# One matmul with ones for the bias and attention terms, and 20 products per body from body 18

### What does this kernel compute?

```python
mask = (seq != 0).astype(jnp.float32)
item_emb = lut[seq]                       # (1024, 200, 128)
u = item_emb @ s_w + s_b                  # to (1024, 4, 200, 128)
capsule_b = jnp.zeros((b, K, s))
for _ in range(3):
    capsule_b = jnp.where(m == 0, -10000.0, capsule_b)
    c = softmax(capsule_b, axis=1)
    sv = jnp.einsum('bks,bksd->bkd', c, u)
    v = squash(sv)
    capsule_b = capsule_b + jnp.einsum('bksd,bkd->bks', u, v)
att = jnp.einsum('bd,bkd->bk', lut[seq[:, -1]], v)
w = softmax(att, axis=-1)
final = jnp.einsum('bk,bkd->bd', w, v)
score = final @ emb_table.T               # (1024, 100000) float32
```

### Which lines change?

The bias term and the attention term are both written to one SBUF tile, `terms`, as products, and one matmul with a matrix of ones sums them over the partitions into PSUM. VectorE then picks each partition's own quadrant of the bias term with `blk` and two reductions, in place of two matmuls. The emb_t tiles fall from three to two, and the ring of table pieces grows from 9 to 12. The number of products per body stays 19 in bodies 10 to 17 and is 20 from body 18 on; `PASSES` is laid out anew. On VectorE the attention's end and the next mask move behind the shares.

```diff
-EMBS, EMB_TS, LASTS = 4, 3, 4
+EMBS, EMB_TS, LASTS = 4, 2, 4
-RING, STAGES = 9, 8
-FIRST_SCORE = 10
-FILL = (1, 2, 2, 8, 2, 4)
+RING, STAGES = 12, 8
+FILLS = (
+    (10, (1, 2, 2, 8, 2, 4)),
+    (18, (1, 2, 2, 8, 2, 5)),
+)
 PASSES = (
     ((0,), 0, 76),
     ((0, 1), 76, 98),
...
-    ((5, 6, 7), 76, 98),
-    ((6, 7), 33, 58),
-    ((7,), 0, 10),
-    ((7,), 58, 70),
+    ((4, 5, 6, 7), 6, 36),
+    ((4, 5, 6, 7), 76, 80),
+    ((6, 7), 49, 76),
+    ((7,), 0, 6),
+    ((7,), 36, 49),
+    ((7,), 80, 98),
 )
@@ tensor, body
-                    done = nc.tensor.matmul(row_out, v_sb[i % 2][:, 0:2, :, :]..., bias_sb[:, :], start=True, stop=True)
-                if lane2(i):
-                    pe.wait_ge(prod_ready, i - 1)
-                    done = nc.tensor.matmul(att_out, ones[:, :], att[:, :, :], start=True, stop=True)
-                done.then_inc(rows_done, 1)
+                pe.wait_ge(terms_ready, i + 1)
+                nc.tensor.matmul(terms_out, ones[:, :], terms[:, :], start=True, stop=True).then_inc(terms_done, 1)
...
-                    pe.wait_ge(bm_ready, i + 1)
-                    nc.tensor.matmul(beta_out[:, 0:4, :], to_quad, bm[:, 0:4, :], start=True, stop=False,
-                                     skip_group_check=True)
-                    nc.tensor.matmul(beta_out[:, 4, :], to_24, bm[:, 4, :], start=False, stop=True,
-                                     skip_group_check=True).then_inc(beta_done, 1)
@@ vector, capsules
+                dve.wait_ge(v_ready, i + 1)
                 if lane2(i):
                     dve.wait_ge(last_taken, i - 1)
-                    tt(att[:, :, :], v[:, 2, :, :], last_t..., ALU.mult).then_inc(prod_ready, 1)
+                    tt(terms[:, SK * LX:K * XS]..., v[:, 2, :, :], last_t..., ALU.mult)
+                tt(terms[:, 0:SK * LX]..., v[:, 0:2, :, :],
+                   bias_sb[:, :].unsqueeze(1).unsqueeze(3).to_broadcast([P, 2, K, LX]), ALU.mult).then_inc(terms_ready, 1)
@@ vector, take_back
-                    tt(bm..., row_out..., spread..., ALU.mult).then_inc(bm_ready, 1)
+                    step(tt(own_quad[:, :, :, :].rearrange("p r c j -> p c j r"), bias_out,
+                            blk.unsqueeze(1).unsqueeze(3).to_broadcast([P, SK, QUADS, 4]), ALU.mult))
+                    step(nc.vector.tensor_reduce(beta[:, 0:4, :]..., own_quad..., AX.X, ALU.add))
+                    step(tt(beta24[:, :, :], beta[:, 0:4, :]..., in24..., ALU.mult))
+                    nc.vector.tensor_reduce(beta[:, 4, :], beta24[:, :, :], AX.X, ALU.add)
@@ vector, order
                 take_back(i)
+                if routed(i):
+                    shares(i)
                 if lane2(i):
                     attend(i)
-                if routed(i):
-                    next_mask(i)
-                    shares(i)
+                if routed(i + 1):
+                    next_mask(i + 1)
```

More of the change, by code:

```diff
@@ L47 @@
 NPIECE = -(-ITEMS // PIECE)
-RING, STAGES = 9, 8
-FIRST_SCORE = 10
-FILL = (1, 2, 2, 8, 2, 4)
+RING, STAGES = 12, 8
+GAPS = 6
+FILLS = (
+    (10, (1, 2, 2, 8, 2, 4)),
+    (18, (1, 2, 2, 8, 2, 5)),
+)
 EXP_AT = 2
@@ L56, with gaps_of @@
     ((0, 1), 76, 98),
[L57 to L69, removed]
-    ((5, 6, 7), 76, 98),
-    ((6, 7), 33, 58),
-    ((7,), 0, 10),
-    ((7,), 58, 70),
-)
-PER_BODY = sum(FILL)
-IN_BODIES = (BODIES - FIRST_SCORE) * PER_BODY
+    ((1,), 0, 36),
+    ((1, 2), 36, 76),
+    ((2, 3), 0, 36),
+    ((2, 3), 76, 80),
+    ((2, 3, 4), 80, 98),
+    ((3, 4), 36, 49),
+    ((3, 4, 5), 49, 76),
+    ((5, 6), 36, 49),
+    ((5, 6), 80, 98),
+    ((4, 5, 6), 0, 6),
+    ((4, 5, 6, 7), 6, 36),
[4 more added lines that the diff above has]
+    ((7,), 80, 98),
+)
+def gaps_of(i):
+    return next((gaps for first, gaps in reversed(FILLS) if i >= first), (0,) * GAPS)
+START_OF_BODY = [0]
+for body_of_start in range(BODIES):
+    START_OF_BODY.append(START_OF_BODY[-1] + sum(gaps_of(body_of_start)))
+IN_BODIES = START_OF_BODY[-1]
 def items(q):
@@ L131, in tables @@
     pick[four, 0, four] = SEQ / K
[L133 to L139, removed]
     parts = [np.eye(P, dtype=np.float32), blk, in24, blk24.reshape(P, -1), blk / K, blk24.reshape(P, -1) / K,
-             pick.reshape(P, -1), spread.reshape(P, -1), to_quad, to_24]
+             pick.reshape(P, -1)]
     return np.concatenate([np.asarray(a, np.float32) for a in parts], axis=1)
-WIDTHS = (P, 4, 4, 16, 4, 16, K * XS, 5 * SK, P, P)
+WIDTHS = (P, 4, 4, 16, 4, 16, K * XS)
 def build(nc, index, table, table_t, w, w_t, bias, bias_rows, consts, out):
@@ L179, in build @@
         q_pads = sb("q_pads", [P, 2 * (GROUP * SK + K)])
-        bm = sb("bm", [P, 5, SK])
+        terms = sb("terms", [P, XS * K])
+        own_quad = sb("own_quad", [P, 4, SK, QUADS])
+        beta = sb("beta", [P, 5, SK])
+        beta24 = sb("beta24", [P, SK, 4])
         lt = sb("lt", [P, TILES, QROWS])
@@ L193, in build @@
         last_t = [sb(f"last_t{b}", [P, GROUP]) for b in range(LASTS)]
-        att = sb("att", [P, K, GROUP])
         att_top = sb("att_top", [P, GROUP])
@@ L207, in build @@
         part = [const[:, int(a):int(b)] for a, b in zip(edges[:-1], edges[1:])]
-        ident, blk, in24, blk24, quarter, quarter24, pick, spread, to_quad, to_24 = part
+        ident, blk, in24, blk24, quarter, quarter24, pick = part
         blk24 = blk24.rearrange("p (r j) -> p r j", j=4)
@@ L211, in build @@
         pick = pick.rearrange("p (y k x) -> p y k x", y=3, k=K)
-        spread = spread.rearrange("p (r y k) -> p r y k", r=5, k=K)
         qpad = q_pads[:, 0:2 * GROUP * SK].rearrange("p (y x c) -> p y x c", y=2, c=SK)
@@ L231, in build @@
         norm_out = b_ps[:, 0:K * XS]
-        row_out = b_ps[:, 0:K]
-        att_out = b_ps[:, 64:64 + K * GROUP].rearrange("p (k x) -> p k x", k=K)
-        beta_out = b_ps[:, 256:256 + 5 * SK].rearrange("p (r y) -> p r y", y=SK)
+        terms_out = b_ps[:, 0:K * XS]
+        bias_out = terms_out[:, 0:SK * LX].rearrange("p (c j r) -> p c j r", j=QUADS, r=4)
+        att_out = terms_out[:, SK * LX:K * XS].rearrange("p (k x) -> p k x", k=K)
         loaded = sem("loaded")
@@ L252, in build @@
         q_done = sem("q_done")
-        rows_done = sem("rows_done")
-        prod_ready = sem("prod_ready")
+        terms_ready = sem("terms_ready")
+        terms_done = sem("terms_done")
         q_ready = sem("q_ready")
-        bm_ready = sem("bm_ready")
-        beta_done = sem("beta_done")
         l_done = [sem(f"l_done{u}") for u in range(2)]
@@ L290, in fills @@
         def fills(i, n):
[L292 to L295, removed]
+            first = START_OF_BODY[i] + sum(gaps_of(i)[:n])
+            return range(first, first + gaps_of(i)[n])
         def last_gap(i, c):
-            n = fills(i, len(FILL) - 1)
+            n = fills(i, GAPS - 1)
             return n[len(n) * c // FRONT_LATE:len(n) * (c + 1) // FRONT_LATE]
@@ L476, in body @@
                     done.then_inc(q_done, 1)
-                    done = nc.tensor.matmul(row_out, v_sb[i % 2][:, 0:2, :, :].rearrange("p y k x -> p (y k x)"), bias_sb[:, :], start=True, stop=True)
-                if lane2(i):
-                    pe.wait_ge(prod_ready, i - 1)
-                    done = nc.tensor.matmul(att_out, ones[:, :], att[:, :, :], start=True, stop=True)
-                done.then_inc(rows_done, 1)
+                pe.wait_ge(terms_ready, i + 1)
+                nc.tensor.matmul(terms_out, ones[:, :], terms[:, :], start=True, stop=True).then_inc(terms_done, 1)
                 gap(i, 4)
@@ L542, in copy_front @@
                     if f >= LASTS:
-                        act.wait_ge(prod_ready, f - LASTS + 1)
+                        act.wait_ge(terms_ready, f - LASTS + 3)
                     nc.scalar.activation(
@@ L587, in tt @@
                 return nc.vector.tensor_tensor(o, a, b, op)
-            for t in (mask[:, :, :], cpad[:, :, :, :], q_pads[:, :], v_sb[0][:, :, :, :], v_sb[1][:, :, :, :],
+            for t in (mask[:, :, :], terms[:, :], cpad[:, :, :, :], q_pads[:, :], v_sb[0][:, :, :, :], v_sb[1][:, :, :, :],
                       a_ps[:, :], b_ps[:, :], l_ps[:, :, :]):
@@ L639, in capsules @@
                 tt(v[:, 1, :, :], v[:, 1, :, :], old[:, 0, :, :], ALU.add).then_inc(v_ready, 1)
+                dve.wait_ge(v_ready, i + 1)
                 if lane2(i):
                     dve.wait_ge(last_taken, i - 1)
-                    tt(att[:, :, :], v[:, 2, :, :], last_t[(i - 2) % LASTS][:, :].unsqueeze(1)
-                       .to_broadcast([P, K, GROUP]), ALU.mult).then_inc(prod_ready, 1)
+                    tt(terms[:, SK * LX:K * XS].rearrange("p (k x) -> p k x", k=K), v[:, 2, :, :],
+                       last_t[(i - 2) % LASTS][:, :].unsqueeze(1).to_broadcast([P, K, GROUP]), ALU.mult)
+                tt(terms[:, 0:SK * LX].rearrange("p (y k x) -> p y k x", y=2, k=K), v[:, 0:2, :, :],
+                   bias_sb[:, :].unsqueeze(1).unsqueeze(3).to_broadcast([P, 2, K, LX]), ALU.mult).then_inc(terms_ready, 1)
```

(18 more changed lines are left out.)

### What does the profiler show before the change?

One profiled execution on the slowest core, in us unless ns is written; L12 is line 12 of the kernel. 1 busy time (PEld: TensorE's weight loads), 2 busy tenths in 40 slices (PEclk: granted clock), 3 DMA queues, 4 the chain that ended last, 5 costly groups with the idle time before them and its releaser, 6 DMA issues.

```text
span 2602.8 us, 55597 instructions
## 1 busy us (share of the span) xinstructions
PE 2421.0 (93%) x22570; PEld 1382.2 (53%) x22570; DVE 1034.8 (40%) x3272; ACT 1178.8 (45%) x2210; POOL 1524.9 (59%) x1609
## 2 busy tenths in 40 slices
PE   3666679999999999999999999999999999999998
PEld 2445555655665566566666566656666543333332
DVE  2444444444444455554445455445445520000000
ACT  1111124444444444444444444444444456666665
POOL 7777777777777777777777777777777000000000
PEclk9777789999999999999999999999999999999999
DMA  4111159998889888878887777777777689999999
GB/s 149 53 53 54 54 199 355 354 368 321 286 297 360 321 296 292 293 276 283 295 291 279 261 257 260 268 260 256 268 244 254 227 321 341 352 352 369 362 413 398
DMA packets 219213, 715.47 MB, mean 275 GB/s; under 512 B 44496, under 2 KB 44624, under 8 KB 218960
## 3 DMA queue, kind: packets, MB, share of 16 engines
q1 hardware_dynamic: 167760, 606.97, 62.9%
q0 software_dynamic: 51200, 104.96, 13.2%
HBM read 302.15 MB, written 409.60 MB: 273 GB/s over the span
## 4 chain that ended last, share of the span: by engine, by line
PE 83%; POOL 11%; issue 4%; DMA 1%; DVE 0%; ACT 0%; SPq 0%; ACTq 0%
PE sc_ps L360 54%; POOL emb L345 11%; PE et_ps L376 6%; PE l_ps L417 6%; PE a_ps L401 6%; PE a_ps L386 3%; PE a_ps L462 2%; PE a_ps L474 2%; PE a_ps L405 1%; PE a_ps L459 1%; PE b_ps L491 1%; PE b_ps L468 1%; PE b_ps L480 1%; DMA tab<-table_t 1%; PE a_ps L390 0%
## 5 line engine op out<-in xcount | busy, mean ns | idle before, releaser
L345 POOL DMA_INDIRECT emb<-table,idx x1600 | 1524.0, 952 | 488.8 <-issue 487.4
L360 PE MATMUL sc_ps<-tab,final_t 128*128 128x512 f32 x3136 | 1514.5, 608 | 5.3 <-ACT stage L520 4.9
L520 ACT ACTIVATE stage<-sc_ps 128x512 f32<-128x512 f32 x1568 | 931.6, 595 | 908.2 <-PE sc_ps L360 904.8
L360 PEld LDWEIGHTS sc_ps<-tab,final_t 128*128 128x128 f32 x3136 | 514.8, 189 | 651.5 <-ACT stage L520 402.3
L536 ACT ACTIVATE emb_t<-et_ps 128x512 f32<-128x512 f32 (+1 forms) x448 | 242.8, 548 | 366.3 <-PE et_ps L376 366.3
L376 PEld LDWEIGHTS et_ps<-const,emb 128*128 128x128 f32 x1600 | 193.7, 142 | 211.5 <-issue 190.0
L376 PE MATMUL et_ps<-const,emb 128*128 128x128 f32 x1600 | 253.0, 278 | 47.0 <-DMA emb<-table,idx 28.7
L401 PE MATMUL a_ps<-emb,cpad 128*32 128x129 f32 x6144 | 201.6, 277 | 13.4 <-issue 12.4
L417 PE MATMUL l_ps<-emb_t,q_pads 128*8 128x192 f32 x4096 | 204.5, 343 | 0.0
L401 PEld LDWEIGHTS a_ps<-emb,cpad 128*32 128x32 f32 x6144 | 177.4, 112 | 19.5 <-issue 15.9
L598 DVE COPY sums<-a_ps 128x260 f32<-128x260 f32 x66 | 28.3, 428 | 367.7 <-PE a_ps L405 328.8
(11 more groups left out here) (80 smaller groups left out, 1407.4 us busy)
## 6 DMA issues: line engine op xcount, KB each, us to landing
scores<-stage SPq DMA_DIRECT2D x776, 512.0 KB
tab<-table_t SPq DMA_DIRECT2D x371, 512.0 KB
emb<-table,idx POOLq DMA_INDIRECT x1600, 4.4
scores<-stage SPq DMA_DIRECT2D x8, 336.0 KB
tab<-table_t SPq DMA_DIRECT2D x3, 336.0 KB
idx<-index SPq DMA_DIRECT2D x1, 787.5 KB, 4.5
const<-consts SPq DMA_DIRECT2D x1, 330.0 KB, 5.1
w_sb<-w SPq DMA_DIRECT2D x1, 256.0 KB, 5.3
```

The lines of the kernel that those rows point to most:

```text
L345: pool.indirect_dma_start(emb[b][:, t, 0:HID], None, table, bass.IndirectOffsetOnAxis(ap=idx[:, f, t:t + 1], axis=0),).then_inc(gathered[b ...
L360: nc.tensor.matmul(sc_ps[n % 2][:, 0:cols(q, c)], final_t[:, m * P:(m + 1) * P], tab[u % RING][:, c * COLS:c * COLS + cols(q, c)], start=T ...
L520: nc.scalar.activation(stage[store % STAGES][:, c * COLS:c * COLS + cols(q, c)], sc_ps[n % 2][:, 0:cols(q, c)], ACT.Copy).then_inc(copied, 1)
```

### What were the times without the change?

| | before |
|---|---|
| median of 3 runs | 2611.22 us (2608.36 to 2616.97) |
| the profiled execution | 2604.58 us, its span 2602.8 us |
| TensorE busy | 2421.0 us (93%) |
| ScalarE / VectorE busy | 1178.8 us (45%) / 1034.8 us (40%) |
| GpSimd gathers, 1600 | 1524.0 us busy, 488.8 us idle before them, 487.4 of it issue |
| start of one body's sums and of the next one's | 1500.89 us, 1532.14 us |
| DMA share, 400 to 800 / 800 to 1200 / 1600 to 2000 us | 0.91 / 0.84 / 0.76 |
| DMA share and rate, 2200 us to the end | 0.99, 374 GB/s |
| VectorE's wait for the sums, 800 to 2000 us | 176.5 us in 36 waits |

### What happened to the run time?

Run time went down by 1.5%.

The kernel after takes 2573.45 us (median of 4 runs, 2571.33 to 2577.97), the kernel before in the same session 2614.09 us (4 runs, 2608.36 to 2618.16). The ratio is 0.9848, with a 95% interval from 0.9823 to 0.9874: faster by 1.5%. The profiled executions span 2569.5 us after and 2602.8 us before, 33.3 us less; the comparison of the medians gives 40.6 us, since the profiled execution of the kernel before was 9.5 us under its median (2604.58 us) and that of the kernel after 2.1 us under its own (2571.33 us).

What follows compares the result with a forecast made beforehand. The prediction took TensorE to bound the kernel from about 420 to 2090 us, with GpSimd close behind. Its terms, -37 + 4 + 41 - 45 + 6 = -31 us, gave 2580 us, within 2565 to 2601 us.

Steps and rivals of the forecast that it cites:

- TensorE set the pace at 31.25 us a body: From about 420 to 2090 us: TensorE busy about 99%, one body per 31.25 us; GpSimd's 25 gathers make 31.3 us.
- 0.68 us less per body: In each body: four small TensorE steps of 1.01 us go, one 192-column matmul of 0.33 us comes.
- A product more, 0.86 us: In the bodies from body 18: one product more each, 48 x 0.86 = 41 us more.
- 4 us held back by the gathers in bodies 10 to 17: Around bodies 10 to 17: gathers would hold a faster TensorE, giving back 4 us of the 37 us saved.
- pricing the matmul at 37 us: In some 55 bodies bound by TensorE: 0.68 us less each, so 37 us saved.
- 48 products less at 0.935 us, and 6 us back for the loads: After the last body: products fall from 504 to 456, 45 us less; more table loads give 6 us back.
- VectorE and emb_t free: In the bodies: about 1 us more on VectorE fits its 4.7 us wait; the smaller emb_t ring costs nothing.
- The strongest way to slower: In 48 bodies: TensorE might wait 1.5 us each for table pieces, 72 us more, about 2650 us; slower had 0.04.
- The sum, -31 us: Over the whole kernel: -37 + 4 + 41 - 45 + 6 = -31 us, giving 2580 us.

### Why was the prediction right?

**The main cause.** 48 of the 504 products that used to follow the last body now run inside bodies, where the single matmul has made room for them. Body 63 is the last body that takes in a new group. Up to its start the kernel takes 7.6 us more (2041.9 against 2034.3 us), and from there to the end 40.9 us less (527.6 against 568.5 us); together 33.3 us of span, and 40.6 us between the medians. Neither half does it alone: with the new matmul alone the kernel took 2593.07 us, 18.4 us less than the kernel before beside it, and with the 20 products and the new passes alone 2612.34 us against 2611.49 us. With the matmul and the products together, but the ring of table pieces still at 9, it took 2576.77 us, 34.7 us less.

**Who sets the pace.** The prediction let TensorE set the pace at 31.25 us a body, with GpSimd close behind at 31.3 us for 25 gathers. That TensorE sets it holds: between 420 and 2100 us the kernel after waits for a gather once, 0.6 us. The two figures don't show it, as the body's is the smaller one. They are those of an undisturbed body (31.25 us before, 31.38 us after) and of undisturbed gathers; on the average 25 gathers take 31.4 us before and 31.5 us after, and a body from body 18 to body 63 31.6 and 31.9 us. What holds TensorE behind GpSimd are holes, in which TensorE stands still in rows of small matmuls though it waits for no semaphore, and the prediction counted none. How close it is shows with the new matmul alone: bodies of 30.5 us, 18 waits for gathers, and a chain of waits from 420 us to body 63 that is gathers throughout.

The Trainium skill, DMA: Bandwidth & Descriptors, section SWDGE vs HWDGE vs iDMA, says that the descriptors of a DMA issued from GpSimd are computed by GpSimd itself. The trace is in line with it: a gather holds GpSimd for 0.94 us, 0.30 us pass before the next, and but for the first gather, which waited 1.3 to 1.4 us for its indices, none waited for data or a buffer in the kernels before and after.

**0.68 us less per body.** The sign and the reason held, the size was a little low: with the new matmul alone an undisturbed body falls from 31.25 to 30.5 us, 0.75 us. The new matmul takes 0.41 us and not the 0.33 us of the norm's, but the logits run unbroken.

**A product more, 0.86 us.** In the bodies it costs 0.9 us: 31.25 to 32.16 us with the old matmuls, 30.5 to 31.38 us with the new one. The two errors nearly cancel, which is luck: a body is 0.13 us longer by measurement and 0.18 us by the forecast.

**4 us held back by the gathers in bodies 10 to 17.** From body 11 to body 18 it took 227.4 us before and 223.3 us after, 4.0 us less, where seven bodies at 0.75 us would give 5.3 us: about 1.3 us were held back, not 4, and both traces have holes in this stretch. What was gained there was lost again in holes: over the 45 bodies from body 18 on, what bodies have over 31.25 and 31.38 us sums to 15.2 us before and 21.4 us after. By its own terms the prediction had body 63 at -0.68 x 52 + 4 + 0.86 x 45 = 7.3 us later; 7.6 us were measured. That this fits so well is luck: the forecast is 0.8 us less up to body 18 and 8.1 us more behind it, and measured were 4.5 us less, then 5.9 us more for longer bodies and 6.2 us more of holes. What the prediction did not say is that pricing the matmul at 37 us is only right together with the added products: alone it brought 18.4 us.

**48 products less at 0.935 us, and 6 us back for the loads.** This gave 39 us less behind the bodies; from body 63 to the end 40.9 us were measured, which also hold three bodies with one product more. The rate is as forecast, 107 instructions in 50 us. The longer pass over block 7 alone does cost at the end, where a window of 50 us holds 89 instructions at 419 GB/s. The loads' cost can be estimated: the 48 products should save 48 x 0.935 = 44.9 us behind body 63, less 2.7 us for a product more in each of its three bodies, so 42.2 us, and what is missing from that went to the loads. With the ring of 9 that is 7.1 us with the old matmuls (35.1 us saved) and 5.6 us with the new one (36.6 us saved), so the 6 us were well sized for that ring. The ring of 12, which the sum put at nothing, took half of it back: with 9 pieces the part behind body 63 takes 3.1 us longer, and weight loads wait 24.4 us for table pieces, which with 12 they never do.

**VectorE and emb_t free.** VectorE is busy 74 us more, about 0.95 us per body between 1500 and 2000 us (265.1 against 249.9 us in 16 bodies), and none of it is in the chain of a body after. That two emb_t tiles cost nothing was argued from the order of TensorE's work; no run changed it alone, but in the kernel after no copy into an emb_t tile waits for the logits to free one.

**The strongest way to slower**, 1.5 us of waiting for table pieces per body, did not come: the DMA share between 1600 and 2000 us rose only from 0.76 to 0.80, and between 420 and 2100 us nothing waits for a table piece.

The sum, -31 us, is 2 us short of the difference of the spans and 10 us short of that of the medians; by the interval the kernel is 33 to 46 us faster. The time before that it started from was 2611 us and the median after is 2573 us, within the range given. The steps carry it, but part of the fit is luck: it took 4 us for the gathers' hold, where about 1.3 us came, and that hid the holes, which it hadn't counted; the longer ring it put at nothing.

### What carries over to other kernels?

Where two engines stand within 2% of each other, a saving on the leading one is worth only the distance to the other (18 us of 37 here), unless the same change gives the leader work that otherwise stands at the end. Price such pairs together: moving work into the loop was worth 0 us while the loop was full, and 16 us after room had been made. To see how much room there is, mark the start of one late iteration in the trace and compare it with the end of the other engine's work. In the kernel before, body 63 starts 21.2 us after the start of the last gather; where gathers set the pace it starts 3.7 us after it. The room was thus about 17.5 us, of which only the 3.7 us had to be learned from a later run.

### What did the runs show of the hardware?

TensorE stands still for 0.3 to 3 us now and then inside rows of small matmuls (1.97 us at 453 us before, 2.41 us at 515 us after), and no semaphore explains it. Over the 45 bodies from body 18 on, what bodies have over the undisturbed ones came to 15.2 us before, 21.4 us after, 22.1 us with the 20 products and the new passes alone and 26.2 us with the whole change at a ring of 9; 14.2, 18.3, 18.9 and 22.4 us of that are these holes. I hadn't counted them.

What goes with them is a queue in the page's table of DMA queues, that of the instructions (of the kernel after: packets, MB, share):

```profile
q8 instruction: 177, 2.90, 0.5%
```

Its packets hold 16 KB each and take about 1 us, and there is one for about 250 of TensorE's matmuls and weight loads. In the five traces there are 74 such holes in these bodies, and every one ends 2.2 to 2.8 us after such a packet starts; of all matmuls in the stretch only about 6% start at this distance behind one. The end of a hole keeps this distance from the packet, and its start does not: the packet at 515.3 us starts 0.2 us before its hole, others more than 1 us before. So TensorE seems to wait in a hole for its next instructions. Some 122 packets come in this stretch of each trace and only 12 to 17 leave a hole; why just these do stays open, and no run changed it.

Long rows of products run at 0.935 us each and not at 0.86 us, the same from 345 GB/s to 415 GB/s, with the clock at 1.00; the longest waits there are those of the next weight load for ScalarE's copy (204.6 us in 370 waits after 2100 us in the kernel after). No run shows that these waits make the difference.
